# The last tail of a graph-attention kernel: sums in two banks, two copying engines, fused roots, a row by GpSimd

### Which function is being tuned?

```python
h = relu(layernorm(x))                       # 4096 x 128
h = gnn_input(h, W_gcn) @ W_att              # log map, product, exp map, log map, product
e = h @ a1 + (h @ a2).T
att = softmax(where(adj > 0, e, MASK_FILL), axis=1)
emb = elu(att @ h)
emb[:, 0] = sqrt(1 + sum(emb[:, 1:]**2))
# log map: acosh(emb0) * emb[:, 1:] / norm;  sigmoid of it (column 0: of zero)
# exp map: cosh(norm) and sinh(norm) * s / norm, then column 0 from the others
out = x + expmap0(sigmoid(logmap0(emb)))
```

### What does the change do?

The sums of chunk 4 are kept in two PSUM banks, 256 columns each, and every product of 512 columns becomes two of 256; ScalarE copies the first half when its last product is done, VectorE the second. The elu is taken as max(z, exp(min(z, 0)) - 1), with min(z, 0) made first. The roots are taken as r = v^(-1/2) by exp(-ln/2), with one Newton step, in fused operations, and acosh's argument is the sum of sqrt(max(q, Q_MIN)) and sqrt(1 + max(q, Q_MIN)), so that the roots run on three columns. Of the four exponentials with a scale, two become one over two blocks that VectorE has multiplied by `f`. Sigmoid is written in two halves, and the squares are shared otherwise between the two engines. exp of the negative norm is a second ScalarE operation in place of a reciprocal. VectorE adds three result rows, GpSimd the fourth, and the store goes in two halves. Tile 62 is loaded in two pieces. The tails of chunks 0 to 3 use the new elu and roots too.

```diff
+LAST = TILES - 1
+PIECES = {LAST - 1: 2, LAST: 4}
...
-        sums += [acc[1][:, 0, :], acc[1][:, 1, :]]
+        sums += [acc[1][:, 0, :], None]
+        last_sums = [acc[0][:, h, 0:HALF // 2] for h in range(2)]
...
+            for h in range(2):
+                eng.wait_ge(tail_dve[-1], V[f"o{h}"])
+                if h == 1:
+                    eng.wait_ge(last_row, 2)
+                B = slice(FIRST[-1] + 2 * h, FIRST[-1] + 2 * h + 2)
+                eng.dma_start(out_blocks[:, B, :], xs[:, B, :]).then_inc(stored, 16)
...
             if 0 in stages:
-                for h in range(2):
+                for h, blocks in enumerate(halves_of):
                     eng.wait_ge(tm, mb + (h + 1))
-                    step(eng.reciprocal(s["rden"][:, h * n // 2:(h + 1) * n // 2], Z[:, h, 0:n // 2, 0]))
+                    B = slice(blocks[0], blocks[-1] + 1)
+                    step(eng.reciprocal(s["rden"][:, B], Z[:, h, 0:n // 2, 0]))
+                    own(f"rden{h}")
+                    step(eng.scalar_tensor_tensor(out=Eo[:, B, :], in0=Z[:, h, 0:n // 2, :], scalar=0.0,
+                                                  in1=s["rden"][:, B].to_broadcast([P, n // 2, D]),
+                                                  op0=ALU.min, op1=ALU.mult))
...
-                    step(eng.tensor_scalar(out=Eo[:, B, :], in0=Eo[:, B, :], scalar1=1.0, scalar2=-1.0,
-                                           op0=ALU.min, op1=ALU.add))
-                    own(f"em{h}")
-                    step(eng.tensor_tensor(yo[:, B, :], yo[:, B, :], Eo[:, B, :], op=ALU.max),
-                         2 if h == 1 and lean else 1)
+                    step(eng.scalar_tensor_tensor(out=yo[:, B, :], in0=Eo[:, B, :], scalar=-1.0, in1=yo[:, B, :],
+                                                  op0=ALU.add, op1=ALU.max), 2 if h == 1 and lean else 1)
                 if not lean:
                     own("y1")
-                    square_sums(yo, "q", halves_of[1])
+                    square_sums(yo, "q", halves_of[1][:1])
...
-                step(eng.reciprocal(sp_ro, sp_eo))
-                own("re")
-                step(eng.tensor_tensor(sp_ro, spo, sp_ro, op=ALU.mult))
-                own("quot")
-                step(eng.tensor_tensor(sp_so, sp_eo, sp_ro, op=ALU.add))
+                step(eng.tensor_tensor(sp_ro, spo, sp_eo, op=ALU.mult))
+                own("prod")
+                step(eng.scalar_tensor_tensor(out=sp_no, in0=sp_ro, scalar=-0.5, in1=sp_eo,
+                                              op0=ALU.mult, op1=ALU.mult))
+                own("near")
+                step(eng.scalar_tensor_tensor(out=sp_so[:, 1:3, :], in0=sp_no[:, 1:3, :], scalar=1.5,
+                                              in1=sp_ro[:, 1:3, :], op0=ALU.add, op1=ALU.mult))
                 own("root")
-                step(eng.tensor_scalar(out=s["u"], in0=sp_so[:, 1, :], scalar1=0.5, scalar2=-1.0,
-                                       op0=ALU.mult, op1=ALU.add))
-                step(eng.tensor_scalar(out=s["m"], in0=sp_so[:, 0, :], scalar1=HALF_ROOT, scalar2=S_EPS,
-                                       op0=ALU.mult, op1=ALU.max))
-                own("m")
-                step(eng.scalar_tensor_tensor(out=s["w"], in0=s["u"], scalar=EPS, in1=s["m"],
-                                              op0=ALU.max, op1=ALU.add))
+                step(eng.tensor_tensor(s["w"], sp_so[:, 1, :], sp_so[:, 2, :], op=ALU.add))
...
+                if not lean:
+                    own("f")
+                    B = slice(n // 2, n)
+                    step(eng.tensor_tensor(yo[:, B, :], yo[:, B, :], s["f"][:, B].to_broadcast([P, n // 2, D]),
+                                           op=ALU.mult))
...
-                step(eng.reciprocal(s["ren"], s["en"]))
-                own("ren")
+                step(eng.tensor_tensor(s["diff"], s["en"], s["ren"], op=ALU.subtract))
                 step(eng.tensor_tensor(s["hsum"], s["en"], s["ren"], op=ALU.add))
...
-                result_rows(1)
+                result_rows(1, count=None if lean else n // 2 - 1)
...
-                for b in range(n):
+                for b in range(n) if lean else halves_of[0]:
                     ins = eng.activation(yo[:, b, :], yo[:, b, :], ACT.Exp, scale=s["f"][:, b:b + 1])
+                if not lean:
+                    columns("fy")
+                    B = slice(n // 2, n)
+                    ins = eng.activation(yo[:, B, :], yo[:, B, :], ACT.Exp)
...
+                    for blocks in halves_of:
+                        B = slice(blocks[0], blocks[-1] + 1)
+                        step(eng.activation(sigo[:, B, :], yo[:, B, :], ACT.Exp, scale=-1.0))
...
+            eng.wait_ge(tail_act[-1], A["ssq0"])
+            eng.wait_ge(tail_dve[-1], V["F"])
+            eng.tensor_scalar(out=part, in0=y[:, o + n - 1, 1:D], scalar1=small["F"][:, o + n - 1:o + n], scalar2=None,
+                              op0=ALU.mult).then_inc(last_row, 1)
+            eng.wait_ge(last_row, 1)
+            eng.tensor_tensor(row, part, row, op=ALU.add).then_inc(last_row, 1)
...
+                            eng.wait_ge(half_done[1], 1)
+                            I = slice(OFFSET[of] * P + HALF // 2, OFFSET[of] * P + HALF)
+                            eng.tensor_scalar(out=accS[:, I], in0=last_sums[1], scalar1=hmean[:, 0:1], scalar2=None,
+                                              op0=ALU.add).then_inc(half_copied, 1)
...
+            for b in range(NB):
+                eng.wait_ge(block_masked, b + 1)
+                m = by_block(masks, (TILE0[c_i] + b // PER[c_i]) % MASKS, c_i)[:, b % PER[c_i], :]
+                for h in range(2):
+                    for part in (hi, lo):
+                        ins = nc.tensor.matmul(last_sums[h], part[:, b, :], m[:, h * HALF // 2:(h + 1) * HALF // 2],
+                                               start=(part is hi and b == 0), stop=(part is lo and b == NB - 1))
+                    if b == NB - 1:
+                        ins.then_inc(half_done[h], 1)
```

More of the change, by code:

```diff
@@ L52 @@
 S_EPS = math.sqrt(EPS * (EPS + 2.0))
+Q_MIN = EPS * (EPS + 2.0)
 NORM2_MIN = 1e-30
@@ L55 @@
 HALF_ROOT = 2.0 ** -21
+TAIL_ROOT = 2.0 ** -20
 MASK_FILL = -9000000000000000.0
@@ L64 @@
 V = {n: i + 1 for i, n in enumerate(
-    ["rden0", "rden1", "z0", "z1", "em0", "y0", "em1", "y1", "q1", "lift", "one_q", "re", "quot", "root", "u", "m",
-     "w", "ryn", "f", "half", "ns", "re2", "quot2", "root2", "rn", "ren", "hsum", "diff", "F", "col0",
-     "o0", "o1"])}
+    ["rden0", "zm0", "rden1", "zm1", "z0", "z1", "y0", "y1", "q1", "lift", "clamp", "one_q", "prod", "near", "root",
+     "w", "ryn", "f", "fy", "half", "ns", "prod2", "near2", "root2", "rn", "diff", "hsum", "F", "col0", "o0", "o1"])}
 A = {n: i + 1 for i, n in enumerate(
-    ["acc0", "acc1", "e0", "e1", "q0", "ln1", "exp1", "ln_w", "ex", "ln_x", "sig", "ssq0", "ln2", "exp2", "exp_n"])}
+    ["acc0", "acc1", "e0", "e1", "q0", "ln1", "exp1", "ln_w", "ex", "ln_x", "sig0", "sig", "ssq0", "ln2", "exp2",
+     "exp_n", "exp_m"])}
 NV, NA = len(V), len(A)
 POOLED = (2, 3)
-EXP_M = A["exp_n"] + 1
 G = {n: i + 1 for i, n in enumerate(
-    ["lift", "one_q", "prod", "near", "fix", "root", "ryn", "u", "m", "w", "nry", "f", "ns", "prod2", "near2", "fix2",
+    ["lift", "clamp", "one_q", "prod", "near", "fix", "root", "ryn", "w", "nry", "f", "ns", "prod2", "near2", "fix2",
      "root2", "rn", "rn_s", "hsum", "half", "diff", "F", "col0"])}
@@ L169, in build @@
         small = {n: sb("s_" + n, [P, ROOM], f32) for n in
-                 ["rden", "q", "u", "m", "w", "acosh", "ryn", "f", "ssq", "ns",
-                  "ln2", "e2", "re2", "quot2", "root2", "rn", "en", "ren", "diff", "F", "hsum",
+                 ["rden", "q", "w", "acosh", "ryn", "f", "ssq", "ns",
+                  "ln2", "e2", "root2", "rn", "en", "ren", "diff", "F", "hsum",
                   "nry", "prod2", "near2", "fix2", "rn_s", "half"]}
[L173 to L178, removed]
+        sp = sb("sp", [P, 3, ROOM], f32)
+        sp_e = sb("sp_e", [P, 3, ROOM], f32)
+        sp_r = sb("sp_r", [P, 3, ROOM], f32)
+        sp_s = sb("sp_s", [P, 3, ROOM], f32)
+        sp_near = sb("sp_near", [P, 3, ROOM], f32)
+        sp_fix = sb("sp_fix", [P, 3, ROOM], f32)
         rawG = z[:, 0:8, :].rearrange("p b d -> p (b d)").bitcast(i32).rearrange("p (j i) -> p j i", j=2)
@@ L244, in build @@
         block_masked = sem("block_masked")
-        piece_in = [sem(f"piece_in{j}") for j in range(PER[-1])]
+        piece_in = {tile: [sem(f"piece_in{tile}_{p}") for p in range(count)] for tile, count in PIECES.items()}
+        half_done = [sem(f"half_done{h}") for h in range(2)]
+        half_copied = sem("half_copied")
+        last_row = sem("last_row")
         mm_done = sem("mm_done")
@@ L285, in _ @@
             eng.wait_ge(block_masked, NB)
-            for c in range(CHUNKS):
+            for c in range(CHUNKS - 1):
                 eng.wait_ge(tail_dve[c], V["o1"])
```

(175 more changed lines are left out.)

8 lines of the change are left out of this document (3 added, 5 removed).

### Where does the old version spend its time?

How to read it: one execution, slowest core, us unless ns; L and a number is a source line. 1 busy time by engine, 2 the same in 40 slices (tenths; PEclk the granted TensorE clock), 3 DMA queues, 4 the chain that set the end, 5 groups by cost and what they waited for, 6 DMA issues and landing times.

```text
span 187.1 us, 2684 instructions
## 1 busy us (share of the span) xinstructions
PE 149.8 (80%) x780; PEld 84.1 (45%) x780; DVE 127.8 (68%) x493; ACT 85.9 (46%) x344; POOL 60.3 (32%) x123
## 2 busy tenths in 40 slices
PE   0489998049999999999999999999898988784000
PEld 0379998024556555654444454444353333231000
DVE  0799994779999640089829579737788448684742
ACT  2147998149600000326880226790235596156550
POOL 4496000004888421034502824610003304610400
PEclk9999999955999999999999999999999999999555
DMA  4999999999999999999999999999999999977011
GB/s 136 331 260 212 215 215 215 210 215 212 215 212 213 215 214 216 208 215 213 213 215 214 214 214 215 211 215 213 214 212 216 211 212 216 210 129 300 36 56 58
DMA packets 11103, 38.06 MB, mean 203 GB/s; under 512 B 1232, under 2 KB 1872, under 8 KB 11088
## 3 DMA queue, kind: packets, MB, share of 16 engines
q0 software_dynamic: 9648, 33.56, 89.8%
q1 hardware_dynamic: 1296, 4.19, 6.0%
q10 hardware_dynamic: 144, 0.13, 0.3%
HBM read 69.34 MB, written 2.10 MB: 382 GB/s over the span
## 4 chain that ended last, share of the span: by engine, by line
PE 49%; DMA 27%; ACT 9%; DVE 9%; issue 2%; POOL 1%; DVEq 0%
PE acc L1078 39%; DMA raw<-in_adj_t_dram 25%; PE spare L1065 3%; DMA xs<-in_x_dram 3%; ACT acc L913 2%; PE Z L1027 2%; PE acc L1027 2%; DVE masks L669 2%; PE acc L1018 2%; DVE z L677 1%; PE Z L1010 1%; ACT split L922 1%; ACT E L550 1%; DVE masks L807 1%; PE Z L609 1%
## 5 line engine op out<-in xcount | busy, mean ns | idle before, releaser
L1078 PE MATMUL acc<-masks,split 128*128 128x512 bf16 x512 | 117.2, 384 | 5.4 <-DVE masks L807 5.4
L1078 PEld LDWEIGHTS acc<-masks,split 128*128 128x128 f16 x512 | 50.2, 101 | 64.3 <-DVE masks L807 9.2
L807 DVE TENSOR_SCALAR masks<-raw,w_bf 128x1024 bf16<-128x1024 bf16 (+1 forms) x160 | 59.5, 431 | 16.2 <-DMA raw<-in_adj_t_dram 12.2
L624 POOL DMA_DIRECT2D raw<-in_adj_t_dram x63 | 45.4, 742 | 72.9 <-DVE masks L807 64.8
L550 ACT ACTIVATE E<-y 128x127 f32<-128x127 f32 x60 | 17.7, 299 | 7.3 <-DVE y L387 7.1
L373 DVE RECIPROCAL s_rden<-Z 128x4 f32<-128x4 f32 (+1 forms) x10 | 1.7, 176 | 17.4 <-PE Z L609 17.4
L557 ACT ACTIVATE accS<-acc,hmean 128x512 f32<-128x512 f32 (+1 forms) x10 | 5.5, 597 | 16.6 <-PE acc L1078 16.6
L977 ACT ACTIVATE hmean<-spare 128x1 f32<-128x1 f32 x1 | 0.2, 172 | 27.6 <-PE spare L1065 27.6
L550 ACT ACTIVATION_READ_ACCUMULATOR E<-y 128x1 f32 x60 | 11.4, 190 | 0.0
L1065 PEld LDWEIGHTS spare<-c_gr,H 128*128 128x128 f32 x64 | 10.1, 200 | 2.5 <-issue 0.3
L582 ACT ACTIVATE y<-y,s_f 128x128 f32<-128x128 f32 x32 | 9.9, 390 | 2.9 <-DVE s_f L419 1.7
(11 more groups left out here) (156 smaller groups left out, 147.1 us busy)
## 6 DMA issues: line engine op xcount, KB each, us to landing
raw<-in_adj_t_dram POOLq DMA_DIRECT2D x63, 512.0 KB, 32.9
xs<-in_x_dram SPq DMA_DIRECT2D x4, 512.0 KB, 7.2
out_dram<-xs SPq DMA_DIRECT2D x3, 512.0 KB, 3.6
raw<-in_adj_t_dram POOLq DMA_DIRECT2D x4, 128.0 KB, 46.3
out_dram<-xs SPq DMA_DIRECT2D x2, 256.0 KB, 2.4
masks<-in_weights_dram ACTq DMA_DIRECT2D x1, 128.5 KB, 5.2
```

The costliest lines, as they stand in the source:

```text
L624: eng.dma_start(raw[:, tile % SLOTS, :], adj_t[tile]).then_inc(raw_in[tile % SLOTS], 16)
L807: ins = eng.tensor_scalar(out=by_block(masks, tile % MASKS, c_i)[:, j, :], in0=by_block(raw, tile % SLOTS, c_i)[:, j, :], scalar1=0.0, sca ...
L1078: ins = nc.tensor.matmul(sums[c_i][:, I], part[:, b, :], m[:, I], start=(part is hi and b == 0), stop=(part is lo and b == NB - 1))
```

### How long did it take before?

| | before |
|---|---|
| time, median of 3 runs | 188.8 us (188.65 to 188.87) |
| profiled execution: its time, its span | 188.9 us, 187.1 us |
| PE, DVE, ACT, POOL busy, share of span | 80%, 68%, 46%, 32% |
| chain that ended last: PE, DMA, ACT, DVE | 49%, 27%, 9%, 9% |
| adjacency: 33.56 MB, share of 16 DMA engines | 89.8% |
| 166 to 170 us: PE, DVE, ACT busy | 3.63, 2.14, 1.58 us |
| 170 to 184 us: PE, DVE, ACT, POOL busy | 0.80, 8.51, 8.20, 2.69 us |
| store of 256 KB, issue to landing | 2.4 us |

### What happened to the run time?

The edit cost 0.81% of the run time.

The changed kernel takes 190.34 us (190.26 to 190.43) against 188.74 us in the same comparison: a ratio of 1.0081, with an interval of 1.0071 to 1.009. It is slower by 1.6 us.

What follows compares the result with a forecast made beforehand. The adjacency stream bounds the kernel to the products' end, then one dependent chain on the last four row blocks. Terms summed to about 1.45 us saved, giving 187.4 us, between 186.7 and 188.1.

Steps and rivals of the forecast that it cites:

- The step that failed: End of the program: one dependent chain on the last four row blocks sets the end; GpSimd's row harmful only over 2 us.
- The rival that was named: Last 32 products: 0.2 us each, not 0.115, from doubled weight loads; 6.4 us, time about 190.3; chance of slower 0.06.
- products end earlier (tile 62 in pieces): Before the chain: VectorE's 0.27 us wait for tile 62 shrinks, 0.1 us allowed for half-wide products; net 0.15 us less.
- copies of the sums, from the last product on: After the products: ScalarE's copy overlaps the second half's products, VectorE copies the other half; 0.3 us less.
- elu and squares, to the clamp of their sum: In front of exp VectorE has two more operations, two after it go, squares shared three to one; nothing gained.
- third column of roots, to the first logarithm: Roots in the tail: a third column costs 0.1 us.
- roots to the acosh logarithm: From the root at 175.03 to the logarithm at 176.19: six steps become four, 0.35 us less.
- exponentials, to the logarithm after them: Four exponentials of 1.28 us become two and a half-wide one, 1.06 us; 0.2 us less.
- sigmoid and squares, to the clamp of their sum: Sigmoid in halves lets the squares start early; 0.1 us less.
- from there to F: The reciprocal at 181.59 goes to ScalarE's second exp, and diff comes first; 0.2 us less.
- result rows with GpSimd: Four result rows of 1.14 us become three of 0.86, with GpSimd's row about 1.0; 0.15 us less.
- the last store, with VectorE's four rows: End of the kernel: the last store carries half the bytes; 0.1 us less.

### Why was the prediction wrong?

**The main cause.** The forecast was 187.4 us and the kernel took 190.34, because GpSimd's last operation moved from 175.94 to 182.34 us, and a drain of 6 us follows it at the end of the program, for which the closing barrier waits. It ended at 188.0 us, while SyncE, with all stores landed, was done at 184.7. With the fourth row given back to VectorE, and all the rest of the change kept, the kernel took 186.76 us; with a drain put ahead of the row, 187.61; and a memset of 0.10 us on GpSimd, at the place of the row, made the old kernel take 189.95 in place of 188.78. Of the 1.5 us between the two profiled executions the drain accounts for the 1.1 us by which the span grew; the rest lies outside the span.

**The step that failed.** The prediction let one dependent chain on the last four row blocks, with the store behind it, set the end of the program, and asked of GpSimd only how long the two operations of its row take ("would have to take over 2 us"); what GpSimd's program does behind them was put at nothing. The two operations took 0.72 and 0.45 us. What counted was when GpSimd's program ends, with what still follows there. The number was in the trace of before, on the line of the closing barrier: a drain of 5.95 us, 5.3 us clear of the end. Moving GpSimd's last operation by 6.4 us used up that slack and more. The Trainium skill, "VectorE: DVE Perf Modes", section "The DRAIN you can't avoid", gives the drains that the runtime puts in its preamble and postamble as about 12 ns on all five engines. The drains here carry a line of the kernel, so they need not be the ones meant there; four engines' took 8 to 71 ns, and GpSimd's, at 5.95 us, was of another size.

**The rival that was named.** It gave 190.3 us, nearly the measured time, and was wrong all the same: 256-column products were to show their doubled weight loads. The last 32 took 3.67 us; in the kernel before, the last 16 of 512 columns had taken 3.63. A time that matches is no evidence for its mechanism.

**The terms of the sum.** Read from the two traces up to the last row (positive is time saved; the last line from the kernel with the fourth row on VectorE):

| term | forecast, us | measured, us |
|---|---|---|
| products end earlier (tile 62 in pieces) | 0.15 | 0.28 |
| copies of the sums, from the last product on | 0.3 | 0.25 |
| elu and squares, to the clamp of their sum | 0 | -0.16 |
| third column of roots, to the first logarithm | -0.1 | -0.06 |
| roots to the acosh logarithm | 0.35 | 0.32 |
| exponentials, to the logarithm after them | 0.2 | 0.28 |
| sigmoid and squares, to the clamp of their sum | 0.1 | 0.2 |
| from there to F | 0.2 | 0.22 |
| result rows with GpSimd | 0.15 | -0.25 |
| sum to the end of the last row | 1.35 | 1.08 |
| the last store, with VectorE's four rows | 0.1 | 1.1 |

VectorE's wait for tile 62 vanished, as argued. The copies do not overlap the last products: ScalarE's starts at 169.68 us, with the products over at 169.53; they only run side by side. GpSimd's row was a loss even without the drain: 1.43 us from F's end at 180.91 to the row's end, where four rows on VectorE had taken 1.18 from F's end. With four rows on VectorE the last row ended 183.41 - 182.08 = 1.33 us earlier than before, by terms that were off by up to 0.16 us either way.

**The store.** It was mis-sized most: the last 128 KB landed in 1.8 us, the last 256 KB before in 2.9, and with the row back on VectorE the span ended 2.5 us after the last row instead of 3.65. But most of that is not the halves' doing. The 2.4 us in the table of before is the median of two stores of 256 KB: that of the chunk before, 2.0 us, and the last, 2.9. The kernel before from 182 us on (GB/s in 40 slices), then the stores of the kernel after:

```profile
GB/s 0 0 0 0 0 0 0 0 0 0 0 0 0 0 0 0 0 80 353 386 337 402 337 97 16 32 16 16 32 16 0 0 0 0 0 0 0 0 0 0
...
q14 instruction: 1, 0.01, 0.9%
...
out_dram<-xs SPq DMA_DIRECT2D x1, 256.0 KB, 2.9
```

```profile
out_dram<-xs SPq DMA_DIRECT2D x1, 256.0 KB, 2.0
out_dram<-xs SPq DMA_DIRECT2D x2, 128.0 KB, 1.8
```

The last store of before ran at 337 to 402 GB/s and then trailed at 16 to 32. In the trace's packet records one packet of 8 KB of the instruction queue takes 0.76 us from 184.36 us on, and from its end at 185.11 us the store's last packets follow one by one until 185.85. Of the store's 16 parts 15 had landed by 185.46 us, 2.0 us after the issue, and the last at 186.31. The old kernel with the memset shows the same (a packet of 0.60 us from 184.25 us, 15 parts by 185.35 us, the last at 186.09). In the full change, and in it with the row given back or with the drain ahead of the row, such a packet came at 181.56 to 181.75 us, before the halves moved. So some 0.85 us of the 1.1 seem to hang on where that packet fell, and 0.2 us (1.8 against 2.0) are left for the halves. This is read from traces; no run moved the packet. The change without GpSimd's row was worth 188.78 - 186.76 = 2.0 us (before and after in that comparison), and not the 1.45 that the prediction had for the whole: what it gained beyond the forecast is, as far as the traces tell, this accident of the store.

**What stays open.** The time outside the span is larger by 0.3 to 0.4 us in every kernel that carries the change (190.36 - 188.2, 186.8 - 184.6 and 187.69 - 185.6, against 188.9 - 187.1 before and 189.86 - 188.1 for before with the memset); no run looked for the reason, nor for what places the instruction packet. What GpSimd does in the 6 us no trace shows. Nor was it tried whether the drain grows with the number of loads. With the loads issued by SyncE GpSimd's closing drain took 0.56 us, but that took their conversion away too, so which of the two the drain belongs to is not told apart: by the Trainium skill, "DMA: Bandwidth & Descriptors", section "SWDGE vs HWDGE vs iDMA", a load that converts can only be issued from GpSimd. No run here shows a load from GpSimd without conversion.

### What carries over to other kernels?

Before work is given to an engine that looks idle at the end, read when its program ends, and what its closing instructions take: the slack is counted from the end of its drain, not of its last operation. GpSimd, when it has issued the loads, here owed a drain of 6 us once; either let its program end 6 us before the rest, or put an explicit drain where it is idle (187.61 us against 190.34 with nothing else changed). A last store in halves landed 1.1 us sooner, but the same 256 KB had landed in 2.0 us where no instruction packet ran beside them, so about 0.2 us is what to expect of the halves.

### What did the runs show of the hardware?

- GpSimd's drain takes 5.67 to 6.14 us after some 67 converting loads, in five kernels, whether it begins at 175 or at 182 us, long after the last load has landed, and 0.56 us (with 0.45 of a running operation in it) when one has gone before it or SyncE issued the loads. From the end of GpSimd's last operation it is 5.5 to 5.7 us, against 0.07. The first drain, at 0.3 us, took 0.18 us in the kernel before.
- GpSimd's multiplication by a column of 128x127 f32 took 0.72 to 0.88 us, and its addition of two such tiles 0.45 us; VectorE does both in one operation, four of them in 1.13 us.
- Half as wide products with twice the weight loads ran at the same pace: 32 of 256 columns in 3.67 us, 16 of 512 in 3.63.
- A store of 256 KB landed in 2.0 us, and in 2.8 to 2.9 us where a packet of 8 KB of the instruction queue ran for 0.60 to 0.76 us beside it (the last stores of the kernel before, without and with the memset); two stores of 128 KB landed in 1.8 us each.
